# Two changes of order in a linear-attention and mixture-of-experts layer: the K transposes go behind the V projection, and the expert queue is emptied strictly from its head

### What is the reference?

```python
q, k, v = phi(x @ Wq.T + bq), phi(x @ Wk.T + bk), x @ Wv.T + bv   # phi = elu + 1
for each chunk of 128 tokens:                                     # causal linear attention
    scores = tril(q @ k.T)
    num = scores @ v + q @ S
    den = sum(q * (cumsum(k) + z))
    S, z = S + k.T @ v, z + sum(k)
x1 = layernorm(x + (num / den) @ Wo.T + bo)
g = softmax(x1 @ gate_w.T + gate_b)          # 8 experts, the two largest gates kept
y = sum over e of w[e] * (x1 @ expert_w[e].T + expert_b[e])
out = layernorm(x1 + y)
```

### What was edited?

In `proj_core`, the block that transposes K (32 matmuls against the identity, four copies to `ktm_bf` on VectorE) moves from before the V projection to behind it and behind `free_and_feed(2)`; its PSUM tensors become `q2, q3, q0, q1` in place of `q0` to `q3`. In `ffn_drain`, the search through the queue for the first step that can run is replaced by a look at the head alone: if the head's chunk has no gates yet, nothing is taken. The queue's order is the four bias steps, then expert 0 for chunks 0 to 3, expert 1, and so on.

```diff
--- before.py
+++ after.py
@@ -425,27 +425,6 @@
             build_zmask(0)
             build_qz(0)
 
-        B.wait("PE", "cdv", v_idb)
-        for c in range(CPS):
-            qi = c
-            B.waits("PE", qwait(qi))
-            vpe = None
-            for f in range(KB):
-                B.wait("PE", "cdv", kt_done[f])
-                fn = lambda e, c=c, f=f, qi=qi: e.matmul(
-                    quad[qi][:, f * 128:(f + 1) * 128],
-                    kt_bf[:, f * 512 + c * 128: f * 512 + (c + 1) * 128],
-                    id_bf[:], start=True, stop=True)
-                if f < KB - 1:
-                    B.op("PE", fn)
-                else:
-                    vpe = B.op("PE", fn, inc="cpe")
-            B.wait("DVE", "cpe", vpe)
-            vd = B.op("DVE", lambda e, c=c, qi=qi: e.tensor_copy(
-                ktm_bf[:, c * 1024:(c + 1) * 1024], quad[qi][:]), inc="cdv")
-            ktm_done[c] = ("cdv", vd)
-            qset(qi, (0, 1), [("cdv", vd)])
-
         for c in range(CPS):
             qi = c % 2
             B.waits("PE", qwait(qi))
@@ -478,6 +457,27 @@
             vext_done[c] = va
             qset(qi, (0, 1), [("cac", va)])
         free_and_feed(2)
+
+        B.wait("PE", "cdv", v_idb)
+        for c in range(CPS):
+            qi = (c + 2) % 4
+            B.waits("PE", qwait(qi))
+            vpe = None
+            for f in range(KB):
+                B.wait("PE", "cdv", kt_done[f])
+                fn = lambda e, c=c, f=f, qi=qi: e.matmul(
+                    quad[qi][:, f * 128:(f + 1) * 128],
+                    kt_bf[:, f * 512 + c * 128: f * 512 + (c + 1) * 128],
+                    id_bf[:], start=True, stop=True)
+                if f < KB - 1:
+                    B.op("PE", fn)
+                else:
+                    vpe = B.op("PE", fn, inc="cpe")
+            B.wait("DVE", "cpe", vpe)
+            vd = B.op("DVE", lambda e, c=c, qi=qi: e.tensor_copy(
+                ktm_bf[:, c * 1024:(c + 1) * 1024], quad[qi][:]), inc="cdv")
+            ktm_done[c] = ("cdv", vd)
+            qset(qi, (0, 1), [("cdv", vd)])
 
     def rsqrt_dve(var_ap, out_ap, scr, wait_ev):
         B.waits("DVE", wait_ev)
@@ -944,14 +944,10 @@
         so = ffnq_owner[0]
         while ffnq and (limit is None or n < limit):
             pick = None
-            for i, step in enumerate(ffnq):
-                c = step[-1]
-                if step[0] == "e" and (so * NMAT + 4 + step[1]) >= wptr[0]:
-                    break
-                if c > ffn_done_c[0]:
-                    continue
-                pick = i
-                break
+            step = ffnq[0]
+            c = step[-1]
+            if c <= ffn_done_c[0]:
+                pick = 0
             if pick is None:
                 if limit is None:
                     raise RuntimeError("ffn_drain: no ready step on full drain")
```

### What does the profiler show before the change?

One profiled execution on the slowest core, in us unless ns is written; L12 is line 12 of the kernel. 1 busy time (PEld: TensorE's weight loads), 2 busy tenths in 40 slices (PEclk: granted clock), 3 DMA queues, 4 the chain that ended last, 5 costly groups with the idle time before them and its releaser, 6 DMA issues.

```text
span 2963.1 us, 26413 instructions; the slowest of 8 cores (2939.6 to 2963.1 us)
## 1 busy us (share of the span) xinstructions
PE 1897.3 (64%) x9985; PEld 900.8 (30%) x10144; DVE 999.5 (34%) x1456; ACT 542.3 (18%) x686; POOL 142.6 (5%) x265
## 2 busy tenths in 40 slices
PE   1455464855598556965588555985579554984576
PEld 0132121322243322432234222432234322442232
DVE  0233222333233433343233332334333432334333
ACT  1321111221103210121102211032102211032100
POOL 1000000000000000000000000000000000000000
PEclk8676687967699677976789777996789767996688
DMA  5540365420334104430144203341044302432031
GB/s 170 198 139 15 120 239 212 160 78 8 114 116 154 36 7 154 131 128 15 45 154 142 78 8 113 117 153 43 11 160 142 107 8 82 142 118 79 8 139 60
DMA packets 63346, 303.93 MB, mean 103 GB/s; under 512 B 8172, under 2 KB 8428, under 8 KB 43766
## 3 DMA queue, kind: packets, MB, share of 16 engines
q1 hardware_dynamic: 34326, 163.80, 16.5%
q0 software_dynamic: 28896, 138.43, 13.0%
HBM read 260.26 MB, written 41.94 MB: 102 GB/s over the span
## 4 chain that ended last, share of the span: by engine, by line
PE 52%; DMA 15%; DVE 13%; ACT 10%; issue 8%; DVEq 1%; POOL 0%; ACTq 0%; SPq 0%; POOLq 0%
PE q L912 27%; PE q L744 5%; DMA wb<-escr 5%; PE q L381 5%; DMA wb<-ewT 4%; PE q L457 4%; DMA xtl<-xT 4%; PE q L750 2%; PE q L463 2%; PE q L562 1%; ACT L835 1%; DVE x1f L764 1%; DVE S_f L634 1%; ACT wb L263 1%; ACT x1t_bf L815 1%
## 5 line engine op out<-in xcount | busy, mean ns | idle before, releaser
L912 PE MATMUL q<-wb,x1t_bf 128*128 128x512 bf16 x4000 | 974.6, 406 | 144.7 <-DVE x1f L897 84.3
L912 PEld LDWEIGHTS q<-wb,x1t_bf 128*128 128x128 bf16 x4096 | 420.4, 104 | 710.2 <-issue 296.4
L926 DVE SCALAR_TENSOR_TENSOR x1f<-q,w_all,x1f 128x1024 f32<-128x1024 f32 x256 | 328.2, 1283 | 533.3 <-PE q L912 517.0
L381 PE MATMUL q<-xt_bf,wb 128*128 128x512 bf16 x1008 | 243.6, 396 | 136.8 <-DMA wb<-escr 49.5
L744 PE MATMUL q<-wb,attnTb 128*128 128x512 bf16 x481 | 156.1, 493 | 54.2 <-ACT attnTb L735 53.9
L381 PEld LDWEIGHTS q<-xt_bf,wb 128*128 128x128 bf16 x1024 | 101.6, 101 | 272.8 <-issue 166.4
L404 ACT ACTIVATE etmp<-q,bqc_s 128x512 f32<-128x512 f32 x64 | 44.8, 699 | 708.1 <-PE q L381 698.6
L197 POOL DMA_DIRECT2D wb<-escr x126 | 67.2, 533 | 1732.0 <-PE q L912 647.4
L562 PE MATMUL q<-qt_bf,ktz 128*128 128x128 bf16 x512 | 53.3, 287 | 141.6 <-DVE qtz L540 141.6
L764 DVE TENSOR_TENSOR x1f<-q,x0c 128x1024 f32<-128x1024 f32 x32 | 39.2, 1225 | 278.1 <-PE q L750 278.1
L457 PE MATMUL q<-wb,xt_bf 128*128 128x512 bf16 x496 | 120.6, 396 | 15.4 <-DVE ktm_bf L444 13.6
(11 more groups left out here) (84 smaller groups left out, 1615.1 us busy)
## 6 DMA issues: line engine op xcount, KB each, us to landing
wb<-escr SPq DMA_DIRECT2D x70, 1024.0 KB, 5.3
wb<-escr POOLq DMA_DIRECT2D x70, 1024.0 KB, 7.5
wb<-ewT SPq DMA_DIRECT2D x16, 2048.0 KB
escr<-wb SPq DMA_DIRECT2D x12, 2048.0 KB, 7.7
xtl<-xT POOLq DMA_DIRECT2D x64, 256.0 KB, 4.1
x0c<-x POOLq DMA_DIRECT2D x32, 512.0 KB, 4.6
out<-osb POOLq DMA_DIRECT2D x32, 512.0 KB, 2.9
wb<-escr SPq DMA_DIRECT2D x56, 256.0 KB, 3.0
```

Of the source, the lines that this page charges most:

```text
L381: fn = lambda e, src=src, k=k, f=f: e.matmul(quad[2 + (f % 4) // 2][:, ((f % 4) % 2) * 512:((f % 4) % 2 + 1) * 512], src[:, k * 1024 + f * ...
L912: fn = lambda e, src=src, k=k, c=c, qi=qi, hh=hh: e.matmul(quad[qi][:, hh * 512:(hh + 1) * 512], x1t_bf[:, c * 1024 + k * 128: c * 1024 + ...
L926: e.scalar_tensor_tensor(x1f[:, c * 1024:(c + 1) * 1024], quad[qi][:], w_all[:, c * 8 + e_i: c * 8 + e_i + 1], x1f[:, c * 1024:(c + 1) * 1 ...
```

### How long did it take before?

| what | value |
|---|---|
| two timed runs | 2967.86 and 3132.69 us, median 3050.28 us |
| profiled execution, its own time | 2964.68 us |
| span of its slowest core | 2963.1 us (cores: 2939.6 to 2963.1) |
| TensorE (PE) busy | 1897.3 us, 64% |
| VectorE (DVE) busy | 999.5 us, 34% |
| ScalarE (ACT) busy | 542.3 us, 18% |
| mean granted TensorE clock, of full speed | 0.784 to 0.791 |
| chain that ended last | PE 52%, DMA 15%, DVE 13%, ACT 10%, issue 8% |

### What was expected?

The prediction took TensorE as the bound, with dependency waits in the scan. From 2967.9 us it took 18 us off for the transposes and 5 us for the stall, with the clock even: 2945 us, range 2890 to 3005.

### Did it help?

Faster: a run takes 2.9% less time than it did.

| | before | after |
|---|---|---|
| median of the timed runs, us | 2967.22 | 2880.55 |
| span of the profiled core, us | 2963.1 | 2878.2 |
| PE busy, us | 1897.3 | 1885.0 |
| granted TensorE clock, by core | 0.784 to 0.791 | 0.779 to 0.784 |

The ratio is 0.9705, 95% interval 0.9694 to 0.9715: 87 us faster (0.0295 x 2967). Each kernel has also some executions in which a whole die is slow (up to 3132.69 us before); ratios here leave those out.

The account below looks back on a forecast made before the run.

Parts of the forecast that it names:

- They hide nothing where they stand: Expert steps in the scan: 45 moved to the bulk cover no waits, as VectorE does masking and gates before them.
- The clock "even": Expert steps moved from scan to bulk: 55 us less there against 61 us more in output projections, taken as even.
- 55 us won by the moved steps: 45 expert steps moved to the bulk: a third slow today, they should find the high clock, 55 us less.
- 61 us lost by output projections without a warm start: Output projections behind the moved steps: 512 matmuls go from 0.31 to 0.43 us each, 61 us more.
- The prediction's 0.20 us: TensorE matmuls: one takes 0.20 us at 2.4 GHz, against 0.43 us at 1.2 GHz.
- shortened slightly, 5 us in all: Start of the bulk: the 12 us stall stays, but the next weight load no longer overlaps it, 5 us less in all.
- 18 us less: K transposes moved behind the V projection: 34 us of waits saved, 16 us back through late copies, net 18 us less.
- The 34 us of waiting on the last activations of K: K transposes: the V projection covers their 4.3 us wait in each of 8 super-chunks, 34 us less.
- The copies that now come late: Four VectorE copies behind the K transposes: late behind V, they cost 2 us per super-chunk, 16 us more.
- The way to the slower side: Scan at 1.2 GHz throughout, small matmuls slow too: about 3040 us; slower by over 2% had chance 0.11.

### Why the prediction had the direction and not the size

**What was forecast.** 2945 us, 23 us less than the 2967.9 us it started from, in a range of 2890 to 3005; measured were 2880.55 us, 87 us faster (ratio 0.9705, 0.9694 to 0.9715). Both parts of the change were taken to help or be neutral, and both helped. The terms were 18 us won by the transposes, 5 us by a shorter stall and nothing by the clock. All three were too small, by about 14, 18 and 25 us.

**The main cause.** The gain has two sources that were measured apart. Taking the expert queue strictly from its head, alone, gives about 47 us (0.9840, 0.9820 to 0.9859). Moving the K transposes behind the V projection, alone, gives about 32 us (0.9892, 0.9828 to 0.9957). The first is the larger, and it is made of two nearly equal things: a weight load that no longer competes with the token loads on which the expert layer's bulk (the part of its queue behind the scan) waits (22 us, shown by an experiment), and expert matmuls that now run at 2.4 GHz and no longer at the start of short bursts at 1.2 GHz (a net 25 us, by the traces).

**"They hide nothing where they stand", of the expert steps in the scan: right.** The three great waits of the scan on VectorE and ScalarE are 141.6, 149.9 and 122.3 us before and 141.9, 150.0 and 122.6 us after, with six expert steps per super-chunk less between them. Work put into a scan as a filler fills nothing if it stands behind the waits in program order.

**The clock "even": wrong, by some 25 us, the largest miss.** The forecast set 55 us won by the moved steps against 61 us lost by output projections without a warm start, and took the two as even. The won side was well sized. With the transposes in their new place in both traces, the expert matmuls took 992.8 us with the old queue and 931.9 us with the new one, 61 us less. The lost side was not: the projections rose from 164.0 to 181.3 us, by 17 us and not by 61. Attention transposes and state matmuls, which the forecast left out of its sum, rose from 74.5 to 93.4 us, by 19 us. Net 25 us won. Between the kernel before and after, over the cores with complete records, the medians say the same: 989 to 930 us for the expert matmuls, 165 to 182 us for the projections.

The failed step is the assumption that every projection would go from 0.31 to 0.43 us per matmul; over all 512 it was 0.32 before and 0.35 after. The first projection of a super-chunk never had expert steps ahead of it, and the clock rises inside a projection anyway: 16 matmuls took 5.2 and 5.4 us in two projections of the third super-chunk of the kernel after, where all at 0.43 us would take 6.9 us. Before, the three behind a block of expert steps took 6.2, 4.6 and 3.6 us, so the warm start was not sure either.

That the slow start of each block is a cost by itself, apart from its place in the scan, is shown by the kernel in which all the scan's expert steps stood in one block behind the third gate computation. Still in the scan, six steps took 23.2 us and not 27.3 us, at a granted clock of 0.90 of full speed and not 0.72 to 0.80; the expert matmuls of the whole kernel fell by 43 us, and the kernel was 44 us faster than before (0.9850, 0.9820 to 0.9880). That total is not the clock alone: 17 us of it are waits of the state matmuls that went with the blocks, and 14 us went back in small matmuls that now ran slower. The Trainium skill, "TensorE: Matmul & The Clock Gate", section "What's actually happening", has a gate that passes full rate only after recent activity, at 1.2 or 2.4 GHz. The traces agree with the two levels: 0.43 us between matmuls of 512 columns at the start of a projection, and 0.22 us in the bulk, at a granted clock of 0.98 to 1.00. The prediction's 0.20 us is a little low for the second.

**The stall "shortened slightly, 5 us in all": right mechanism, wrong size.** The prediction named the cause, a weight load that no longer overlaps, and worked its 5 us out from no row. At the start of each bulk VectorE casts eight token pieces as they land, and PE stalls after one expert step. That stall summed to 83 us before and 59 us after (medians of the eight cores). With expert 0's buffer given back one step later, and so the next weight load started behind the stall, and nothing else changed, the stall summed to 61 us and the kernel was 24 us faster (0.9919, 0.9863 to 0.9975). The two traces show where, in the third super-chunk: from the first cast to the first bias result it was 20.2 us before and 14.2 us after. The load began at 1132.0 us, 6.8 us into this stretch; the rest of the stretch took 13.4 us, and in the changed kernel 7.4 us. The Trainium skill, "DMA: Bandwidth & Descriptors", section "Issuing engines are not separate DMA queues", says that transfers interleave on the same 16 engines whoever issues them; the first half of the weight load (1 MB), on SyncE's queue, slowed the token loads on GpSimd's, as this run shows.

**The transposes "18 us less": right in kind, too small by half.** Measured alone: 32 us (13 to 51). The 34 us of waiting on the last activations of K went as forecast (the row is gone). The copies that now come late were forecast to cost 16 us, and did cost about 11. The scores matmuls wait 15.8 us for them and the state matmuls 12.8 us, and the wait for the masked scores grew from 92.9 to 97.8 us: 33 us more. Three waits of the old order went or shrank: 13.6 us of the V projection for the same copies, once in the first super-chunk, 2.1 us of the state matmuls for V, and 6.5 us for K on ScalarE, again in the first super-chunk: 22 us less.

What was missed is again the clock. Of the 32 transposes of a super-chunk, 25 ran in one go behind four waits of 0.9 to 1.5 us, at a granted clock of 0.50 to 0.52 in the two stretches read. Behind the V projection all 32 run without a wait, at 1.00 in the third super-chunk. They took 30.5 us over the kernel before and 15.7 us after, 15 us less. The V projection, no longer behind those gaps, took 116.0 us against 122.4 us where the transposes were left, 6 us less; the scores matmuls took 2 us more. That makes 34 - 11 + 15 + 6 - 2 = 42 us, which is also what lies between the profiled cores (2963.1 and 2920.9 us) and inside the interval of the timed 32 us.

**The sum.** The forecast missed 25 us of clock in the queue, some 18 us of stall and about 14 us of transposes, 57 us in all; 2945 less 57 is 2888, and 2880.55 was measured. The 7 us left are within the wide interval of the transposes' own measurement. The way to the slower side, a scan at 1.2 GHz throughout, did not happen: the granted clock of the scan, in the third super-chunk, fell from 0.68 (1000 to 1120 us) to 0.60 (1000 to 1074 us) of full speed, where 0.5 would be all slow, and the scan got shorter.

**What stays open.** The clock's share of the queue's gain, 25 us, is a difference of two traces, not a run of its own; the one block shows that a gathered run gains, and not how much of the 25 us it is. The stall with the delayed load is 61 us and not 58 to 59; this was not followed further.

### What carries over to other kernels?

A filler pays only if PE would be idle at that point of its program order; compare the waits on either side before giving it credit. If it covers nothing, gather it into one long run, where it pays for the clock's rise once: three short blocks cost 27.3 us here, one cost 23.2 us, and a place in a running bulk some 20.7 us (6 x 3.45). And where a stall waits on loads, look which other transfer is set off within it by a buffer that comes free: moving that release by one step was worth 0.8% here (0.3 to 1.4%), with no work saved.

### What did the runs show that was not expected?

- PE's busy time says little about such a change: it fell by 12 us between the pages shown (1897.3 to 1885.0, part of the records missing before), the kernel by 87 us, and the mean granted clock of the whole kernel even went down a little (0.784 to 0.791 before, 0.779 to 0.784 after) as it got faster, since the scan is colder (0.60) and the bulk was already at 0.98.
- Four waits of 0.9 to 1.5 us ahead of the transposes came before a stretch at the low clock: the 25 transposes that followed in one go took 2.83 us, 0.11 us each, where 32 without the waits took 1.96 us, 0.06 us each.
